# Router with its masks on GpSimd, and three stage borders of a fused two-layer kernel reordered

## What was changed

- Each router: the temperature and the fold of high and low logits are one matmul and one VectorE operation; the distance is taken by ScalarE (Tanh, then Abs); the zone mask, the ranks and the fallback mask are computed by GpSimd (`pool_masks`), whose sums are pairwise additions; the fallback weights are not normalised on their own. VectorE keeps the exponentials and the final weights: 10 operations a router where there were 31.
- Attention A to f1: router A's statistics and normalised rows come in two waves (tiles 0 and 1, tile 2), and its `dve_lo` moves behind the last `normalize_values`.
- f1, block 0: low-rank products in steps 1, 4, 7 and one merge a step in steps 2, 3, 5, 6, 8, 9 (before: products in steps 1, 3, 5, two merges each in 2, 4, 6); router B starts two steps later (`late` 5 for 3).
- f1 to attention B: the first q split and its copies (`tail.act`) move from the last step of f1 to step 12 of its block 1; the statistics for the last two tiles are taken tile by tile; the start of attention B is reordered on ScalarE, VectorE and TensorE.

```diff
 BIAS_ROWS = GROUP + 1
...
-    def dve_statistics(self):
-        dve, x, b = self.nc.vector, self.keep["x"], self.b
-        for j, a in enumerate(self.tiles):
-            ins = dve.bn_stats(b["stats"][:, j, :], x[:, a, :])
+    def dve_statistics(self, n=0):
+        dve, x, b, wave = self.nc.vector, self.keep["x"], self.b, self.waves[n]
+        for j in wave:
+            ins = dve.bn_stats(b["stats"][:, j, :], x[:, self.tiles[j], :])
         ins.then_inc(self.stats_done, 1)
-        dve.wait_ge(self.stats_done, self.r + 1)
+        dve.wait_ge(self.stats_done, self.v + n + 1)
         dve.sem_inc(self.keep["passed"], 1)
-        for j in range(self.n):
+        for j in wave:
             ins = dve.bn_aggr(b["mv"][:, j, :], b["stats"][:, j, :])
         ins.then_inc(self.aggr_done, 1)
 
...
+    def pe_transposes_of(self, n):
+
+        pe = self.nc.tensor
+        pe.wait_ge(self.xn_ready, self.v + n + 1)
+        for g, part in enumerate(self.sets):
+            for k, c in enumerate(range(part.start, part.stop)):
+                for j in self.waves[n]:
+                    ins = pe.transpose(self.bank(g)[:, k, j * P:(j + 1) * P], self.xn[:, j, c * P:(c + 1) * P],
+                                       self.keep["ident"][:])
+            if n == len(self.waves) - 1:
+                ins.then_inc(self.xt_ready, 1)
...
     def pe_logits_back(self):
-        pe, e = self.nc.tensor, 2 * EXPERTS
+        pe, e = self.nc.tensor, EXPERTS
         pe.wait_ge(self.lg_saved, self.r + 1)
         pe.sem_inc(self.keep["passed"], 1)
         for j in range(self.n):
-            ins = pe.transpose(self.banks[-1][:, j * e:(j + 1) * e], self.b["lg"][:, j * P:(j + 1) * P],
-                               self.keep["ident"][0:e, 0:e])
+            ins = pe.matmul(self.banks[-1][:, j * e:(j + 1) * e], self.b["lg"][:, j * P:(j + 1) * P],
+                            self.keep["fold"][:], start=True, stop=True)
         ins.then_inc(self.lgT_ready, 1)
...
     def dve_logits(self):
-        dve, v, e = self.nc.vector, self.part, EXPERTS
+        dve = self.nc.vector
         dve.wait_ge(self.lgT_ready, self.r + 1)
-        lgT = self.banks[-1][:, 0:self.n * 2 * e].rearrange("p (j e) -> p j e", e=2 * e)
-        dve.tensor_copy(v("lg2"), lgT).then_inc(self.lgT_saved, 1)
-        dve.wait_ge(self.lgT_saved, self.r + 1)
-        self.link(dve.tensor_tensor(v("z0"), v("lg2")[:, :, 0:e], v("lg2")[:, :, e:], ALU.add))
-        dve.tensor_scalar(v("z"), v("z0"), self.keep["inv_temp"][:, 0:1], None, ALU.mult).then_inc(self.z_done, 1)
-
-    def act_tanh_logits(self):
+        lgT = self.banks[-1][:, 0:self.n * EXPERTS].rearrange("p (j e) -> p j e", e=EXPERTS)
+        dve.tensor_scalar(self.part("z"), lgT, self.keep["inv_temp"][:, 0:1], None, ALU.mult).then_inc(self.z_done, 1)
+
+    def act_distance(self):
+
         act = self.nc.scalar
         act.wait_ge(self.z_done, self.r + 1)
         act.activation(self.part("th"), self.part("z"), ACT.Tanh, scale=0.5).then_inc(self.th_done, 1)
-
-    def dve_distance(self):
-
-        dve, v = self.nc.vector, self.part
-        dve.wait_ge(self.th_done, self.r + 1)
-        self.link(dve.tensor_scalar(v("sig"), v("th"), 0.5, 0.5, ALU.mult, ALU.add))
-        self.link(dve.tensor_scalar(v("diff"), v("sig"), GOLD_C, None, ALU.subtract))
-        dve.scalar_tensor_tensor(v("dist"), v("diff"), -1.0, v("diff"), ALU.mult, ALU.max).then_inc(self.dist_done, 1)
-        self.link(dve.tensor_scalar(v("below"), v("z"), 0.0, None, ALU.is_le))
-        self.link(dve.scalar_tensor_tensor(v("zone"), v("z"), LOGIT_LO, v("below"), ALU.is_ge, ALU.mult))
+        act.wait_ge(self.th_done, self.r + 1)
+        act.activation(self.part("dist"), self.part("th"), ACT.Abs, bias=self.keep["off_center"][:, 0:1],
+                       scale=0.5).then_inc(self.dist_done, 1)
 
     def act_tanh_dist(self):
         act, te, dist = self.nc.scalar, self.part("te"), self.part("dist")
...
         act.activation(te[:, 0], dist, ACT.Tanh, scale=-0.5 / 0.1).then_inc(self.te_done, 1)
         act.activation(te[:, 1], dist, ACT.Tanh, scale=-0.5 / 0.3).then_inc(self.te_done, 1)
 
-    def dve_ranks(self):
-
-        dve, v, n, e = self.nc.vector, self.part, self.n, EXPERTS
+    def pool_sum(self, src, halves, quarters, out):
+
+        pool = self.nc.gpsimd
+        steps = src, halves, quarters
+        for a, b in zip(steps, steps[1:]):
+            w = b.shape[-1]
+            self.pool_link(pool.tensor_tensor(b, a[..., 0:w], a[..., w:2 * w], ALU.add))
+        self.pool_link(pool.tensor_tensor(out, quarters[..., 0], quarters[..., 1], ALU.add))
+
+    def pool_masks(self):
+
+        pool, v, n, e = self.nc.gpsimd, self.part, self.n, EXPERTS
+        mask = v("mask")
+        pool.wait_ge(self.z_done, self.r + 1)
+        pool.tensor_scalar(v("below"), v("z"), 0.0, None, ALU.is_le)
+        self.pool_link(pool.tensor_scalar(v("first"), v("z"), LOGIT_LO, None, ALU.is_ge))
+        self.pool_link(pool.tensor_tensor(mask[:, 0], v("first"), v("below"), ALU.mult))
+        self.pool_sum(mask[:, 0], v("halves"), v("quarters"), v("in_zone"))
+        self.pool_link(pool.tensor_scalar(v("none"), v("in_zone"), 0.5, None, ALU.is_lt))
         d_i = v("dist").unsqueeze(3).to_broadcast([P, n, e, e])
         d_j = v("dist").unsqueeze(2).to_broadcast([P, n, e, e])
         flat = "p j a b -> p j (a b)"
-        dve.wait_ge(self.dist_done, self.r + 1)
-        self.link(dve.tensor_tensor(v("closer"), d_j, d_i, ALU.is_lt))
-        self.link(dve.tensor_tensor(v("tied"), d_j, d_i, ALU.is_equal))
-        self.link(dve.tensor_tensor(v("tied_first").rearrange(flat), v("tied").rearrange(flat),
-                                    self.keep["tril"][:].unsqueeze(1).to_broadcast([P, n, e * e]), ALU.mult))
-        self.link(dve.tensor_tensor(v("ahead"), v("closer"), v("tied_first"), ALU.add))
-        self.link(dve.tensor_reduce(v("rank"), v("ahead"), AX.X, ALU.add))
+        pool.wait_ge(self.dist_done, self.r + 1)
+        self.pool_link(pool.tensor_tensor(v("farther"), d_j, d_i, ALU.subtract))
+        self.pool_link(pool.tensor_tensor(v("behind").rearrange(flat), v("farther").rearrange(flat),
+                                          self.keep["ties"][:].unsqueeze(1).to_broadcast([P, n, e * e]), ALU.subtract))
+        self.pool_link(pool.tensor_scalar(v("ahead"), v("behind"), 0.0, None, ALU.is_lt))
+        self.pool_sum(v("ahead"), v("halves_i"), v("quarters_i"), v("rank"))
+        self.pool_link(pool.tensor_scalar(v("first"), v("rank"), 2.0, None, ALU.is_lt))
+        pool.tensor_tensor(mask[:, 1], v("first"), self.per_token("none"), ALU.mult).then_inc(self.mask_done, 1)
 
     def dve_exponentials(self):
 
         dve, v = self.nc.vector, self.part
         dve.wait_ge(self.te_done, 2 * self.r + 2)
-        self.link(dve.tensor_scalar(v("num"), v("te"), 1.0, None, ALU.add))
-        self.link(dve.tensor_scalar(v("den"), v("te"), -1.0, 1.0, ALU.mult, ALU.add))
-        self.link(dve.reciprocal(v("rden"), v("den")))
-        self.link(dve.tensor_tensor(v("ex"), v("num"), v("rden"), ALU.mult))
-
-    def dve_fall_back(self):
-
-        dve, v = self.nc.vector, self.part
-        self.link(dve.tensor_tensor(v("w_in"), v("ex")[:, 0], v("zone"), ALU.mult))
-        self.link(dve.tensor_reduce(v("w_sum"), v("w_in"), AX.X, ALU.add))
-        self.link(dve.tensor_scalar(v("none"), v("w_sum"), 1e-8, None, ALU.is_lt))
-        self.link(dve.scalar_tensor_tensor(v("fb"), v("rank"), 2.0, v("ex")[:, 1], ALU.is_lt, ALU.mult))
-
-    def dve_closest(self):
-        dve, v = self.nc.vector, self.part
-        self.link(dve.tensor_reduce(v("fb_sum"), v("fb"), AX.X, ALU.add))
-        self.link(dve.tensor_scalar(v("fb_clip"), v("fb_sum"), 1e-8, None, ALU.max))
-        self.link(dve.reciprocal(v("fb_r"), v("fb_clip")))
-        self.link(dve.tensor_tensor(v("fb_gate"), v("fb_r"), v("none"), ALU.mult))
+        self.dve_link(dve.tensor_scalar(v("den"), v("te"), -1.0, 1.0, ALU.mult, ALU.add))
+        self.dve_link(dve.reciprocal(v("rden"), v("den")))
+        self.dve_link(dve.scalar_tensor_tensor(v("ex"), v("te"), 1.0, v("rden"), ALU.add, ALU.mult))
 
     def dve_weights(self):
         dve, v = self.nc.vector, self.part
-        self.link(dve.tensor_tensor(v("fb_w"), v("fb"), self.per_token("fb_gate"), ALU.mult))
-
-        self.link(dve.tensor_tensor(v("w_all"), v("w_in"), v("fb_w"), ALU.add))
-        self.link(dve.tensor_reduce(v("all_sum"), v("w_all"), AX.X, ALU.add))
-        self.link(dve.tensor_scalar(v("all_clip"), v("all_sum"), 1e-8, None, ALU.max))
-        self.link(dve.reciprocal(v("all_r"), v("all_clip")))
-        self.link(dve.tensor_tensor(self.w_fin[:, 0:self.n], v("w_all"), self.per_token("all_r"), ALU.mult))
+        dve.wait_ge(self.mask_done, self.r + 1)
+        self.dve_link(dve.tensor_tensor(v("chosen"), v("ex"), v("mask"), ALU.mult))
+        self.dve_link(dve.tensor_tensor(v("w_all"), v("chosen")[:, 0], v("chosen")[:, 1], ALU.add))
```

(185 more changed lines are left out.)

37 lines of the change are left out of this document (20 added, 17 removed).

## What the kernel has to compute

```python
x = x + attn_a(layernorm(x))      # 16 heads of 16, groups of 32, half of the heads shifted by 16
x = x + ffn(layernorm(x))         # f1
x = x + attn_b(layernorm(x))      # 16 heads, 4 kv heads, rope, window 64 and 16 meta keys
x = x + ffn(layernorm(x))         # f2, same weights

def router_weights(x, Wr, temperature):            # ffn: 8 experts
    inhibition = sigmoid(x @ Wr / temperature)
    in_zone = (inhibition >= 0.5 - log(4 / 3)) & (inhibition <= 0.5)
    distance = abs(inhibition - 1 / e)
    w = exp(-distance / 0.1) * in_zone
    no_expert = w.sum(-1) < 1e-8
    fb = exp(-distance / 0.3)
    fb_w = fb * (mask of the 2 largest fb);  fb_w = fb_w / clip(fb_w.sum(-1), 1e-8)
    w = where(no_expert, fb_w, w)
    return w / clip(w.sum(-1), 1e-8)
# out = sum over experts e of w[e] * (silu(x @ gate_e) * (x @ up_e)) @ down_e
# experts 0 and 1 have low-rank products added to their matrices
```

## The kernel as it stood

| | |
|---|---|
| median of three runs | 315.22 us (312.29 to 320.16) |
| the profiled execution | 314.09 us; span of its slowest core 312.3 us |
| spans of the 8 cores | 302.9 to 312.3 us |
| busy, share of the span | PE 86%, PEld 74%, DVE 62%, ACT 38%, POOL 22% |
| chain that ended last | PE 63%, DVE 21%, issue 6%, ACT 5% |

### Its profile

One profiled execution on the slowest core, in us unless ns is written; L12 is line 12 of the kernel. 1 busy time (PEld: TensorE's weight loads), 2 busy tenths in 40 slices (PEclk: granted clock), 3 DMA queues, 4 the chain that ended last, 5 costly groups with the idle time before them and its releaser, 6 DMA issues.

```text
span 312.3 us, 7302 instructions; the slowest of 8 cores (302.9 to 312.3 us)
## 1 busy us (share of the span) xinstructions
PE 267.0 (86%) x2838; PEld 231.1 (74%) x2838; DVE 193.3 (62%) x539; ACT 118.2 (38%) x306; POOL 70.1 (22%) x106
## 2 busy tenths in 40 slices
PE   8789686598589999899996597998885999999992
PEld 3446565587378999899996355776674999899992
DVE  4418336647678657886565559788457566876552
ACT  3446431223133433233337237675531243333330
POOL 1476722100304300011222147365200100000000
PEclk9799987589599999999999759799998799999999
DMA  6993500023000000000003001000000000010000
GB/s 190 302 305 121 199 3 4 2 67 96 1 2 1 0 2 0 2 1 3 0 2 67 0 0 40 14 3 2 2 0 0 3 0 2 0 36 1 4 0 34
DMA packets 8018, 11.81 MB, mean 38 GB/s; under 512 B 1165, under 2 KB 3886, under 8 KB 7984
## 3 DMA queue, kind: packets, MB, share of 16 engines
q1 hardware_dynamic: 7260, 11.22, 11.7%
q10 hardware_dynamic: 724, 0.13, 0.2%
HBM read 9.90 MB, written 0.52 MB: 33 GB/s over the span
## 4 chain that ended last, share of the span: by engine, by line
PE 63%; DVE 21%; issue 6%; ACT 5%; DMA 1%; POOL 1%; DVEq 0%; ACTq 0%; POOLq 0%
PE f_gate_ps L894 12%; PE f_out_ps L894 12%; PE f_up_ps L894 12%; PE aa_qkv_ps L749 4%; PE f_misc_ps L1315 3%; DVE f_up_ps L1068 3%; DVE f_mid_lo L1085 2%; PE aa_att_ps L777 2%; PE aa_s_ps L764 2%; ACT f_mid_hi L996 2%; DVE keep_x L1050 2%; PE at_pT_ps L1753 2%; PE at_yT_ps L1776 2%; DMA keep_x<-in_x 1%; ACT at_probsT L1590 1%
## 5 line engine op out<-in xcount | busy, mean ns | idle before, releaser
L996 ACT CAST f_mid_hi<-f_up_ps 128x256 fp32r<-128x256 f32 (+1 forms) x64 | 25.1, 393 | 78.8 <-DVE f_up_ps L1068 77.6
L894 PE MATMUL f_out_ps<-keep_w_hi,f_mid_hi 128*128 128x256 f32 x144 | 42.4, 294 | 7.3 <-DVE f_mid_lo L1085 7.2
L1068 DVE TENSOR_TENSOR f_up_ps<-f_up_ps,f_silu 128x256 f32<-128x256 f32 (+1 forms) x64 | 29.1, 454 | 27.3 <-PE f_up_ps L894 26.7
L1085 DVE TENSOR_TENSOR f_mid_lo<-f_up_ps,f_mid_hi 128x256 fp32r<-128x256 f32 (+1 forms) x64 | 28.7, 448 | 23.8 <-ACT f_mid_hi L996 23.4
L894 PE MATMUL f_out_ps<-keep_w_lo,f_mid_hi 128*128 128x256 f32 x144 | 41.1, 286 | 0.0
L894 PE MATMUL f_out_ps<-keep_w_hi,f_mid_lo 128*128 128x256 f32 x144 | 41.1, 285 | 0.0
L987 ACT ACTIVATE f_silu<-f_gate_ps 128x256 f32<-128x256 f32 (+1 forms) x64 | 25.9, 405 | 38.2 <-PE f_gate_ps L894 38.2
L408 POOL TENSOR_TENSOR keep_w_lo<-aa_stage,keep_w_hi 128x512 fp32r<-128x512 f32 x24 | 29.9, 1274 | 36.1 <-ACT keep_w_hi L403 36.1
L1050 DVE SCALAR_TENSOR_TENSOR keep_x<-f_out_ps,keep_w_fin,keep_x 128x256 f32<-128x256 f32 x72 | 33.5, 475 | 6.5 <-issue 3.2
L894 PEld LDWEIGHTS f_out_ps<-keep_w_hi,f_mid_hi 128*128 128x128 f32 x144 | 28.0, 194 | 9.1 <-DVE f_mid_lo L1085 7.6
L894 PEld LDWEIGHTS f_out_ps<-keep_w_lo,f_mid_hi 128*128 128x128 f32 x144 | 28.0, 194 | 0.0
(11 more groups left out here) (219 smaller groups left out, 621.4 us busy)
## 6 DMA issues: line engine op xcount, KB each, us to landing
aa_stage<-in_pieces SPq DMA_DIRECT2D x8, 768.0 KB, 9.2
aa_wa<-in_wa SPq DMA_DIRECT2D x1, 768.0 KB, 7.6
out<-keep_x SPq DMA_DIRECT2D x4, 128.0 KB, 1.7
keep_x<-in_x SPq DMA_DIRECT2D x1, 384.0 KB, 4.7
aa_lowA<-in_lowA SPq DMA_DIRECT2D x1, 384.0 KB, 15.2
aa_lowB<-in_lowB SPq DMA_DIRECT2D x1, 384.0 KB, 14.7
ab_w<-in_wb SPq DMA_DIRECT2D x1, 384.0 KB, 3.3
at_vw<-ab_v SPq DMA_DIRECT2D x4, 96.0 KB, 2.6
```

What stands on the lines that cost most here:

```text
L894: ins = pe.matmul(out_ap, a, b, start=(n == 1), stop=(n == 3 * len(pairs)))
L996: act.copy(mid_hi[s % MIDS][:, cols], up_ps[k][:, cols]).then_inc(hi_done, 1)
L1068: dve.tensor_tensor(up_ps[k][:, cols], up_ps[k][:, cols], silu[k][:, cols], ALU.mult).then_inc(mid_done, 1)
L1085: dve.tensor_tensor(mid_lo[s % MIDS][:, cols], up_ps[k][:, cols], mid_hi[s % MIDS][:, cols].bitcast(F32), ALU.subtract).then_inc(lo_done, 1)
```

## Expected

TensorE is busy 86%, but the chain of waits leaves it at expert-stage starts and the border into attention B. Gains 9 - 1 + 4.2 + 4 + 1.5 + 1 - 2 = 16.7 us give 298.5; predicted 299 us, range 292 to 307.

## Measured

The kernel now needs 5.6% less time.

The kernel with the change takes 0.944 times the kernel before, 95% interval 0.939 to 0.950: 5.6% faster, some 17.6 us of 315.35 (the median of its six executions), so about 297.7 us. The ratio rests on two executions of the change (296.48 and 297.68 us), because in the other four some cores ran at a lower clock, in the profiled one (304.85 us) cores 0 and 1, so the rows of after are those of core 4 (span 294.6 us, clock 0.939).

What follows compares the result with a forecast made beforehand.

Steps and rivals of the forecast that it cites:

- The starts of the expert stages: Starts of f1 and f2: 31 router operations on VectorE become ten, about 4.6 us each, 9 together, less 1 for masks.
- GpSimd's masks: In the routers: masks moved to GpSimd take about 5 us, arriving about in time; 1 us taken off for two stages.
- The forecast's rival: All four routers: masks take 11 us and more, VectorE waits 6 us each, about 322 us; chance of slower 0.02.
- The border into attention B: From f1 to attention B: earlier q split saves 3.7 us, tile-wise statistics and new order 0.5; 4.2 us in the sum.
- The forecast's two parts of it: Border into attention B: 3.7 us from the earlier split of q, 0.5 from tile-wise statistics and the new order.
- The routers of the second blocks: Router B's at the block borders: VectorE time in the chain saved, about 3 us in f1 and 1 in f2.
- The waves in attention A: At the start of f1: router statistics taken in waves should give 1.5 us.
- The wait in step 9 of f1: In f1, step 9: TensorE must wait for the merge of the same step, 2 us lost.
- The clock: TensorE's clock: shorter idle lets it fall less, 1 us gained.

## Review

### Why the prediction was right, and which of its terms were not

The forecast was 299 us; measured is a ratio of 0.944, some 297.7 us. Steps are counted by VectorE's 64 products of gate and up, one for each expert half and block: 1 to 32 are the first expert stage f1, 33 to 64 the second, f2. Main cause of the gain: most of the router leaves VectorE's program. With the router's change alone the kernel took 0.958 times the time before (13 us of the 17.6). With the old order at the border into attention B put back, all else as in the change, it took 5.4 us more. The two make 18.4 us, each known to some 2 us; the new merge schedule takes 0.8 of them back.

- **The starts of the expert stages: forecast 9 us less 1, measured 9.5.** The forecast took 31 operations on VectorE at some 0.23 us each down to ten, the same gain at both starts. Products 1 to 5 of f1 fell from 19.1 to 12.3 us, 33 to 37 in f2 from 12.2 to 9.6. In f1 1.6 us of the 6.9 belong to the spread merges: with the old merge schedule these products took 13.9 us. About 1.4 us more are TensorE's clock: before, it is busy 14.21 us for 80 matmuls at a granted clock of 0.83, and with the router's change alone 12.76 us for 85 at 1.00 (core 4). In f2 the gain is 2.6 and not 4.5 us because TensorE became the limit: of the 12.19 us of before it waited 4.72, of the 9.57 of the change it waits 1.20, and the next four steps, where it waits for nothing, take it 9.10 us. The Trainium skill, "VectorE: DVE Perf Modes", section on the TRN2 errata, gives an fp32 tensor_tensor of N elements as (N + 151) / 0.96 ns, confirmed there for 512 and 2048 elements; an estimate by it for 24 elements is 182 ns. This case's trace agrees, with 0.18 us for `keep_r_w_all` of 24 elements in f1, and it has 0.16 to 0.18 us for operations of 2 and 3 elements. So here operations have to be removed, not shrunk.
- **GpSimd's masks: forecast 5 us and in time, measured 6.0 us in f1, in time, and 5.4 us in f2, 0.56 us late.** There are 15 operations a router, not 16, and the three of 192 elements take 0.51, 0.60 and 0.70 us, where the forecast had 0.5. In f1 they end at 72.68 us and are read at 72.91. In f2 the steps are of 256 columns, shorter than the 352 of f1, and VectorE stands idle for 0.56 us until the masks are there. When the ranks were computed twice both starts grew by nearly all of it (2.9 and 2.6 us). The forecast's rival, masks that take twice as long and eat up the gain, is so shown to be a real mechanism: half as much again on this chain took 11.3 of the 17.6 us back. The Trainium skill, "GPSIMD Engine Reference", section 3.1, has a tensor_tensor of 2048 fp32 elements at 1.96 times VectorE's time. In this trace two mask tensor_tensor in f2 (128 elements) take 0.40 and 0.47 us on GpSimd, and with the masks on VectorE 0.29 and 0.29, 1.4 and 1.6 times as long. With the masks on VectorE the kernel was 7.4 us slower than the change: the slower engine wins since it works beside the chain.
- **The border into attention B: forecast 4.2 us, measured 4.0 in the medians and 5.4 by the run with the old border.** Right in mechanism and near in size. The last down products now start 0.5 us after the last product's low part begins, in place of waiting for ScalarE's split, copies and 1.28 us of table load. The forecast's two parts of it, 3.7 and 0.5 us, weren't measured apart.
- **The routers of the second blocks: forecast 4 us, measured about 1.3. This step failed.** It counted VectorE's time in the chain as gain, 3 us in f1 and 1 in f2. But TensorE had waited for VectorE there only 0.95 us in f1 and 0.78 in f2, in the first and the last of these lines of before (core 4, idle time in brackets); with the change it waits at neither place. Products 11 to 21 went from 30.3 to 29.7 us, 41 to 49 from 19.1 to 18.3. The middle line is the start of f2, and the line of the change below answers to it:

```profile
121.29 0.39 PE L894 MATMUL f_out_ps<-keep_w_hi,f_mid_hi 128*128 128x256 f32 x1 [0.95 <-DVE f_mid_lo L1085]
...
232.72 0.39 PE L894 MATMUL f_out_ps<-keep_w_hi,f_mid_hi 128*128 128x256 f32 x1 [3.62 <-DVE f_mid_lo L1085]
...
258.02 0.39 PE L894 MATMUL f_out_ps<-keep_w_hi,f_mid_hi 128*128 128x256 f32 x1 [0.78 <-DVE f_mid_lo L1085]
```

```profile
226.18 0.39 PE L914 MATMUL f_out_ps<-keep_w_hi,f_mid_hi 128*128 128x256 f32 x1 [1.20 <-DVE f_mid_lo L1108]
```

- **The waves in attention A (statistics and normalised rows of the tiles in two parts): forecast 1.5 us, measured nothing that can be told. This step failed too.** The end of attention A lost 0.86 us of GpSimd and the normalising from its chain, but gained a wait: the low parts moved behind the last values, and TensorE waits for ScalarE's 0.49 and VectorE's 1.03 us ahead of the logits. The first gate products of f1 came at the lower clock on all 40 cores of five kernels with waves (1.76 us for six), and near the full one (0.96 to 1.18) on 9 of 24 without. With the three tiles' statistics taken at once again the kernel took 0.945 times the time before, as much as with waves.
- **The wait in step 9 of f1: forecast 2 us lost, measured 2.3** in products 5 to 11, which the old schedule gives back. What the forecast lacked is that the spread merges gain 1.6 us in the steps before. In sum they cost 0.8 us in the first block.
- **The clock: forecast 1 us gained, without a working; measured 1.6 in f2,** beside the 1.4 in the start of f1 that the first point contains. Windows of core 4, before and with the change, over the starts of f2 (products 33 to 37, 37 to 41, 41 to 49); behind the colon the end and the length, then busy us (instructions) of PE, PEld, DVE, ACT, POOL, the granted clock, DMA share and GB/s:

```profile
220.78:232.97 12.19, 7.46 (x59) 6.89 (x58) 9.36 (x39) 3.17 (x11) 0.00 (x0) 1.00 0.00 0
232.97:243.63 10.66, 10.66 (x79) 10.66 (x79) 6.64 (x21) 3.31 (x9) 0.89 (x2) 0.84 0.01 2
243.63:262.68 19.05, 18.27 (x153) 17.82 (x152) 14.16 (x46) 6.83 (x21) 0.00 (x0) 1.00 0.00 1
```

```profile
216.86:226.43 9.57, 8.25 (x66) 7.84 (x67) 6.17 (x20) 3.46 (x12) 4.21 (x15) 1.00 0.00 0
226.43:235.53 9.10, 9.10 (x79) 9.10 (x79) 6.64 (x20) 3.31 (x9) 0.92 (x2) 1.00 0.01 2
235.53:253.86 18.33, 18.33 (x155) 18.08 (x154) 10.46 (x26) 7.22 (x22) 4.22 (x15) 1.00 0.00 1
```

  The same 79 matmuls take 10.66 us at a granted clock of 0.84 and 9.10 at 1.00. TensorE is busy 7.46 of 12.19 us ahead of the first and 8.25 of 9.57 ahead of the second. The Trainium skill, "TensorE: Matmul & The Clock Gate", Part 1, says that the gate sets the clock by how busy TensorE has been recently; the trace agrees.

The errors went both ways: 2.7 us too much for the second blocks and 1.5 for the waves, against 1.5 too little for the starts and 0.6 for the clock. Stage by stage the kernel gained about 14 us, some 2.5 less than the 16.7 forecast, and the time of the slowest core fell by 17.6, which is 3.5 more than the stages show. That these two differences nearly cancel is luck. What makes the second isn't shown; one part is that the slowest core stood 4.6 us above the median core in the profiled execution before, and 2.2 and 3.1 us in the two executions of the change that its ratio rests on.

### What to carry to other kernels

Small dependent operations on the engine that paces a pipeline cost their fixed time each; give them to an engine that has nothing to do there, even a slower one, as long as its chain ends before the result is read, and compare that end in each stage, since a stage with shorter steps has less cover. Where TensorE does most of the work, take as gain of such a removal only the time that TensorE waits for that engine, and not the operations' own time: in the second blocks here 1.7 us of waits stood against 4 us forecast. A longer wait can be paid again behind it in TensorE's clock: after 3.6 us of it the next 79 matmuls took 1.6 us more than after 1.2.

### What the runs showed that was not expected

- Half as much again on GpSimd's mask chain (2.7 to 3.2 us a router) cost 11.3 us when the ranks were computed twice: 1.3 to 2.8 of them in the 12 steps behind the start of f2, where the granted clock fell (0.74 in the first 11.5 us there on core 0).
- GpSimd's tiny operations of 2 to 24 elements take 0.19 to 0.28 us and 0.07 us to the next, where VectorE's mostly take 0.16 to 0.19 and 0.02: a step of such a chain costs some 0.3 us on GpSimd and 0.2 on VectorE.
- The stretch from attention A's first row maximum to the first product took 39.7 to 44.8 us on cores of the same kernel (before); changes of 1 us there can't be told by the time of the slowest core.
